# Row maxima handed on as two bf16 levels instead of three, in an attention kernel with a cross part and a causal part

**Profile.** How to read it: one execution, slowest core, us unless ns; L and a number is a source line. 1 busy time by engine, 2 the same in 40 slices (tenths; PEclk the granted TensorE clock), 3 DMA queues, 4 the chain that set the end, 5 groups by cost and what they waited for, 6 DMA issues and landing times.

```text
span 445.3 us, 9319 instructions
## 1 busy us (share of the span) xinstructions
PE 373.1 (84%) x3206; PEld 173.8 (39%) x3206; DVE 358.7 (81%) x945; ACT 265.5 (60%) x620; POOL 167.3 (38%) x298
## 2 busy tenths in 40 slices
PE   4547598899899988899899698879899998999674
PEld 2322223344344433344333333444445544455231
DVE  5578578999989899988999723669999999999941
ACT  2312178877888788877888566535455554555432
POOL 1774314423343234422200011134555555555433
PEclk9998569999999999999999989999999999999965
DMA  4487969967584667645460022022233222332200
GB/s 121 140 167 188 183 142 185 211 144 151 124 186 124 142 138 156 173 110 119 87 149 9 1 53 50 9 56 55 75 91 101 68 67 74 89 90 80 69 25 24
DMA packets 62000, 47.06 MB, mean 106 GB/s; under 512 B 19992, under 2 KB 57322, under 8 KB 61954
## 3 DMA queue, kind: packets, MB, share of 16 engines
q1 hardware_dynamic: 60702, 45.88, 44.1%
q10 hardware_dynamic: 1252, 0.59, 0.4%
HBM read 27.84 MB, written 17.92 MB: 103 GB/s over the span
## 4 chain that ended last, share of the span: by engine, by line
DVE 37%; PE 28%; ACT 12%; issue 9%; POOL 6%; DMA 5%; SPq 3%; ACTq 0%; POOLq 0%; DVEq 0%
DVE neg_max_f L1200 9%; DVE neg_max L1094 8%; ACT probs L904 6%; PE psum L652 6%; PE psum L611 5%; DVE kv_one L1267 3%; POOL qk_f L509 3%; POOL qk_rest L515 2%; PE psum L637 2%; PE psum L592 2%; DVE kv_sel L1261 2%; DVE kf_rows L1172 2%; PE psum L669 2%; ACT qk_levels L850 2%; ACT qk_raw L850 2%
## 5 line engine op out<-in xcount | busy, mean ns | idle before, releaser
L1094 DVE TENSOR_REDUCE neg_max<-psum 128x2 f32<-128x512 f32 x256 | 167.0, 681 | 23.7 <-PE psum L611 22.0
L904 ACT ACTIVATE probs<-psum 128x512 f32<-128x512 f32 x256 | 144.5, 597 | 39.3 <-PE psum L637 37.4
L611 PE MATMUL psum<-stacks 54*128 54x256 bf16 x512 | 94.2, 287 | 25.2 <-ACT probs L904 10.1
L637 PE MATMUL psum<-stacks 57*128 57x256 bf16 x512 | 92.3, 279 | 0.7
L652 PE MATMUL psum<-probs,v_cols 128*32 128x256 f32 x1024 | 82.7, 395 | 1.6 <-ACT pv_out L850 0.5
L611 PEld LDWEIGHTS psum<-stacks 54*128 54x128 bf16 x512 | 33.3, 96 | 88.9 <-issue 43.9
L1200 DVE TENSOR_REDUCE neg_max_f<-psum 128x4 f32<-128x512 f32 x64 | 43.5, 686 | 11.5 <-PE psum L784 11.5
L509 POOL TENSOR_TENSOR qk_f<-qk_raw,mask_all 128x512 f32<-128x512 f32 x16 | 20.3, 1271 | 86.2 <-ACT qk_raw L850 86.2
L540 POOL TENSOR_SCALAR_AFFINE_SELECT probs_f<-probs_f 128x512 f32<-128x512 f32 x64 | 40.8, 649 | 23.2 <-ACT probs_f L959 20.4
L959 ACT ACTIVATE probs_f<-psum 128x512 f32<-128x512 f32 x64 | 36.3, 595 | 6.3 <-PE psum L799 4.0
L637 PEld LDWEIGHTS psum<-stacks 57*128 57x128 bf16 x512 | 31.3, 95 | 9.2 <-ACT probs L904 5.3
(11 more groups left out here) (131 smaller groups left out, 584.5 us busy)
## 6 DMA issues: line engine op xcount, KB each, us to landing
stacks<-pairs SPq DMA_DIRECT2D x32, 384.0 KB
pairs<-qk_levels SPq DMA_DIRECT2D x31, 192.0 KB, 2.2
pairs<-qk_levels SPq DMA_DIRECT2D x31, 128.0 KB, 2.1
qf_levels<-qf_lev SPq DMA_DIRECT2D x32, 96.0 KB, 1.8
qf_stack<-qf_levels SPq DMA_DIRECT2D x16, 192.0 KB, 2.9
xs<-in_x SPq DMA_DIRECT2D x16, 128.0 KB, 3.7
ctx<-in_ctx SPq DMA_DIRECT2D x16, 128.0 KB, 2.3
mask_all<-in_mask_Bx1x_fk SPq DMA_DIRECT2D x16, 128.0 KB, 3.7
```

Source lines behind the costliest of these rows:

```text
L611: last = mm(psum[:, bank_max[b.times(H, h) % len(bank_max)], t * C:(t + 1) * C], stacks[first:first + MAX_X, b.slot(RING), 0, h // 2, t * ...
L637: last = mm(psum[:, bank_exp[h % 2], t * C:(t + 1) * C], stacks[first:first + ROWS_X, b.slot(RING), 1, h // 2, t * P:(t + 1) * P], stacks[ ...
L904: nc.scalar.activation(probs[:, quad % 2, j, :], psum[:, bank_exp[e % 2], :], ACT.Exp)\
L1094: v.tensor_reduce(out=neg_max[:, nxt.slot(), h % 2, h // 2 * PT:(h // 2 + 1) * PT], in_=psum[:, bank_max[nxt.times(H, h) % len(bank_max)], ...
```

**Starting point.**

| what | value |
|---|---|
| median time | 450.59 us |
| the profiled execution: time, span | 447.04 us, 445.3 us |
| busy share of the span: PE, DVE, ACT, POOL | 84%, 81%, 60%, 38% |
| 60 to 240 us (cross steps alone): PE, DVE, ACT busy | 165.11, 163.64, 142.72 us of 180 |
| 290 to 430 us (causal steps alone): PE, DVE, ACT busy | 122.94, 124.62, 71.31 us of 140 |
| granted TensorE clock in those two stretches | 0.99, 0.98 |
| chain that ended last, by engine | DVE 37%, PE 28%, ACT 12%, issue 9%, POOL 6%, DMA 5% |
| maxima of the cross part (L1094, x256), of the causal part (L1200, x64) | 167.0 us, 43.5 us busy |
| the chain between 372 and 400 us, by line | `neg_max_f` 29.5%, `kv_one` 9.6%, `kv_sel` 7.3%, `kf_rows` L1172 7.0% and L1171 6.1%, `maxf_rest` L1031 5.0% |

**Computes.**

```python
# cross part: target and source are read as (channels 128, positions 256), 16 heads of 8 channels
dot = jnp.einsum('bhdt,bhds->bhts', q, k) / math.sqrt(HEAD_DIM)
dot = mask * dot - (1.0 - mask) * NEG
amap = jax.nn.softmax(dot, axis=-1) * mask
out = jnp.einsum('bhts,bhds->bhdt', amap, v)
...
# causal part: 16 heads of 16 channels, k and v of the head that the gate picks for each token
att = jnp.einsum('bhqd,bkd->bhqk', q, k_shared) * (1.0 / math.sqrt(hd))
att = jnp.where(causal[None, None, :, :], att, -jnp.inf)
att = jax.nn.softmax(att, axis=-1)
y = jnp.einsum('bhqk,bkd->bhqd', att, v_shared)
...
x = x + jnp.tanh(g_xattn[0]) * cross(layernorm(x), ctx)
x = x + jnp.tanh(g_ffn[0]) * causal(layernorm(x))
```

**Modification.** The row maxima are split into two bf16 levels in both parts. The second level is the f32 maximum minus the first level, rounded to bf16, written directly; the f32 remainder and the third level are gone. DVE's split goes from four dependent operations to two. The turn reads 64 columns instead of 96 in the cross part and 32 instead of 48 in the causal part, the copies and the DMAs carry as many rows, and the contraction of the second scores is 56 instead of 57 rows (cross) and 98 instead of 99 (causal). Queries, keys and the mask keep three levels. In the cross part both remaining operations come before the first maximum of the step; before, the last two came after it.

```diff
+MAX_LEVELS = 2
-ROWS = MAX_ROW + LEVELS
+ROWS = MAX_ROW + MAX_LEVELS
-    ROWS_X = MAX_X + LEVELS
+    ROWS_X = MAX_X + MAX_LEVELS
-        max_rest = sb("max_rest", [P, 2, HP * PT])
-        max_levels = sb("max_levels", [P, 2, LEVELS, HP * PT], BF16)
-        max_rows = sb("max_rows", [LEVELS * H * PT, P], BF16)
+        max_levels = sb("max_levels", [P, 2, MAX_LEVELS, HP * PT], BF16)
+        max_rows = sb("max_rows", [MAX_LEVELS * H * PT, P], BF16)
-        maxf_rest = sb("maxf_rest", [P, H])
-        maxf_levels = sb("maxf_levels", [P, LEVELS * H], BF16)
-        maxf_rows = sb("maxf_rows", [LEVELS * H, P], BF16)
+        maxf_levels = sb("maxf_levels", [P, MAX_LEVELS * H], BF16)
+        maxf_rows = sb("maxf_rows", [MAX_LEVELS * H, P], BF16)
-                    sp.dma_start(stacks[first:first + LEVELS, b.slot(RING), 0],
+                    sp.dma_start(stacks[first:first + MAX_LEVELS, b.slot(RING), 0],
-            def split_max(part, neg, levels, rest, signal, mark):
-
-                if mark is not None:
-                    chain.passed(mark)
+            def split_max(part, neg, levels, signal, mark):
+
                 if part == 0:
                     return chain.mark(v.tensor_copy(levels[0], neg))
-                if part == 1:
-                    return chain.mark(v.tensor_tensor(rest, neg, levels[0], ALU.subtract))
-                if part == 2:
-                    return chain.mark(v.tensor_copy(levels[1], rest))
-                v.tensor_tensor(levels[2], rest, levels[1], ALU.subtract).then_inc(signal, 1)
+                chain.passed(mark)
+                v.tensor_tensor(levels[1], neg, levels[0], ALU.subtract).then_inc(signal, 1)
...
                 if live(s):
-                    split = split_part(1, split)
+                    split_part(1, split)
                 for h in range(H):
...
-                    if h == 0:
-                        if live(s):
-                            split = split_part(2, split)
-                        if live(s):
-                            split_part(3, split)
...
-                split = split_part(1, split)
-                split = split_part(2, split)
-                split_part(3, split)
+                split_part(1, split)
                 if live(nxt2):
 
                     chain.passed(head)
```

More of the change, by code:

```diff
@@ L177, in flamingo_kernel @@
         qf_stack = sb("qf_stack", [ROWS, RING, H, T], BF16)
-        one_rows = sb("one_rows", [LEVELS, HP * C], BF16)
+        one_rows = sb("one_rows", [MAX_LEVELS, HP * C], BF16)
         neg_max = sb("neg_max", [P, 2, 2, HP * PT])
-        max_rest = sb("max_rest", [P, 2, HP * PT])
-        max_levels = sb("max_levels", [P, 2, LEVELS, HP * PT], BF16)
-        max_rows = sb("max_rows", [LEVELS * H * PT, P], BF16)
+        max_levels = sb("max_levels", [P, 2, MAX_LEVELS, HP * PT], BF16)
+        max_rows = sb("max_rows", [MAX_LEVELS * H * PT, P], BF16)
         probs = sb("probs", [P, 2, GROUPS, PT * C])
@@ L248, in flamingo_kernel @@
         out_written = sem("out_written")
-        MAX_COLS = LEVELS * HP * PT
+        MAX_COLS = MAX_LEVELS * HP * PT
         LEVEL_DMAS = len(Q_RUNS) + len(K_RUNS)
@@ L388, in cross_step @@
                             sp.dma_start(stacks[par * HALF + MAX_X:par * HALF + ROWS_X, :, 1, :, :],
-                                         one_rows[:, :].unsqueeze(1).to_broadcast([LEVELS, RING, HP * C]))\
+                                         one_rows[:, :].unsqueeze(1).to_broadcast([MAX_LEVELS, RING, HP * C]))\
                                 .then_inc(S["ones_in"], DMA)
@@ L623, in turn_max @@
                     pe.wait_ge(S["f_q_copied"], 1)
-                nc.tensor.transpose(psum[0:LEVELS * H * PT, BANK_C, 0:P // 2].bitcast(BF16),
+                nc.tensor.transpose(psum[0:MAX_LEVELS * H * PT, BANK_C, 0:P // 2].bitcast(BF16),
                                     max_levels[:, :, :, :].rearrange("p r l x -> p (r l x)"),
@@ L791, in f_turn_max @@
                 pe.wait_ge(S["f_max_split"], b.times(1, 1))
-                nc.tensor.transpose(psum[0:LEVELS * H, bank_max_f[1], 0:P // 2].bitcast(BF16), maxf_levels[:, :],
+                nc.tensor.transpose(psum[0:MAX_LEVELS * H, bank_max_f[1], 0:P // 2].bitcast(BF16), maxf_levels[:, :],
                                     ident_bf[:, :]).then_inc(S["f_maxT_mm"], 1)
@@ L872, in copy_max @@
                         act.wait_ge(max_in[last.slot()], last.uses(2 * DMA, 2 * DMA))
-                    copy(max_rows[:, :], psum[0:LEVELS * H * PT, BANK_C, 0:P // 2].bitcast(BF16))\
+                    copy(max_rows[:, :], psum[0:MAX_LEVELS * H * PT, BANK_C, 0:P // 2].bitcast(BF16))\
                         .then_inc(S["maxT_copied"], 1)
@@ L975, in causal_step @@
                         act.wait_ge(f_max_in[last.slot()], last.uses(DMA, DMA))
-                    copy(maxf_rows[:, :], psum[0:LEVELS * H, bank_max_f[1], 0:P // 2].bitcast(BF16))\
+                    copy(maxf_rows[:, :], psum[0:MAX_LEVELS * H, bank_max_f[1], 0:P // 2].bitcast(BF16))\
                         .then_inc(S["f_maxT_copied"], 1)
@@ L1073, in split_part @@
                 def split_part(part, mark):
-                    return split_max(part, neg_max[:, s.slot()], [max_levels[:, :, l, :] for l in range(LEVELS)],
-                                     max_rest[:, :, :], S["max_split"], mark)
+                    return split_max(part, neg_max[:, s.slot()], [max_levels[:, :, l, :] for l in range(MAX_LEVELS)],
+                                     S["max_split"], mark)
                 def moments_part(part, b, mark=None):
@@ L1206, in split_part @@
                     if live(nxt):
-                        return split_max(part, neg_max_f[:, :], [maxf_levels[:, l * H:(l + 1) * H] for l in range(LEVELS)],
-                                         maxf_rest[:, :], S["f_max_split"], mark)
+                        return split_max(part, neg_max_f[:, :],
+                                         [maxf_levels[:, l * H:(l + 1) * H] for l in range(MAX_LEVELS)],
+                                         S["f_max_split"], mark)
                 def moments_part(part, mark=None):
```

**Effect.** New time over old: 0.9619, so faster.

The changed kernel takes 434.29 us (median of 4 runs, 432.48 to 438.98), the kernel before 452.23 us in the same comparison (449.83 to 453.97). The ratio is 0.9619, 95% interval 0.9574 to 0.9664: 3.8% faster, some 17 us. The ratio compares fast executions alone: it leaves out the one of 438.98 us, a slow one, so it isn't the quotient of the two medians. The profiled execution took 432.48 us, its span is 430.7 us (before: 447.04 and 445.3).

The account below looks back on a forecast made before the run. VectorE was taken to bound the causal steps; 6.4 us saved there, less some given back against GpSimd, with 0 to 1 us for the cross part, was taken as minus 6: 444.5 us, between 441.5 and 449.

Parts of the forecast that it names:

- What limits a causal step: Causal steps: VectorE sets the pace through maxima, split, `kv_sel`, `kv_one` and `kf_rows`, then TensorE's turn of keys and next scores.
- 0.40 us per step for the split: Causal steps: `kv_sel` starts near 383.07 instead of 383.47 us, 0.40 us sooner; over 16 splits about 6.4 us.
- 0 to 1 us for the cross part: All 16 cross steps: removed work mostly lengthens VectorE's wait for TensorE's scores; 0 to 1 us, narrower turns, copies, transfers included.
- Less some of it given back where VectorE's later operations slide against GpSimd's: Causal steps: part of the 6.4 us is lost since a small subtraction takes 174 or 486 ns; minus 6 taken.
- two more operations falling into such an overlap: Causal steps, strongest way to not faster: 2 x 0.31 us cost against 0.40 saved, plus 3.5 us, 454 us; slower 0.04.
- The sign of the slide: Causal steps: VectorE's later operations sliding against GpSimd's was counted only as giving back some of the 6.4 us.
- One contraction row less is worth nothing: Second scores' contraction: one row less was counted as worth nothing.
- narrower turns next to nothing: Narrower turns, copies and transfers of the maxima: counted within the 0 to 1 us for all 16 cross steps.

**Why the prediction was wrong.**

**The main cause.** The kernel took 434.29 us against 452.23. In the causal part every step became 0.97 us shorter, 8.31 instead of 9.28, and only 0.40 of it is the removed work. The other 0.57 us came from a collision that the 0.40 us undid: VectorE's cast of the keys' remainder had been starting 0.06 us behind a GpSimd subtraction and lasted 0.64 us, until GpSimd was done; now it starts 0.05 us ahead of it and lasts 0.17. A kernel with the old three-level split and a useless ScalarE copy that merely makes GpSimd's subtraction later was 5.8 us faster than the kernel before (444.39 against 450.21), with steps of 8.80 us. The two-level kernel with a useless 0.13 us of VectorE work ahead of the cast was 7.7 us slower than without (441.97 against 434.29, medians of two separate measurements), with steps of 9.03 us. That last number is the sum of the parts: 9.28 less 0.40 for the split plus 0.13 for the added operation is 9.01.

**What limits a causal step: right.** The prediction said that VectorE sets the pace through the maxima, the split, the selection and the key rows. TensorE's turn of the keys did wait for the last key row (0.57 us idle, released by it). After the change that wait is gone and the chain, as the profile follows it, runs through TensorE from one step's scores to the next turn of keys. But that turn still starts 0.05 us behind VectorE's last key operation (371.18 and 371.23 us), as it did before (387.26 and 387.31), and right as TensorE gets free. Both engines' lists now take the same 8.31 us, so work taken off one of them alone may bring nothing more; no run here tried it.

**0.40 us per step for the split: right.** `kv_sel`, VectorE's first operation behind the split, was said to start 0.40 us sooner; the time from the start of the split's cast to `kv_sel` fell from 1.03 to 0.61 us. Only 13 of the 16 steps counted lie back to back, where it makes 5.2 us instead of 6.4.

**0 to 1 us for the cross part: right.** With two levels in the cross part alone the kernel was not measurably faster (ratio 1.0027, 0.9995 to 1.006), and with two levels in the causal part alone it had the gain (0.9643, 0.9588 to 0.9699). In the cross steps VectorE's wait for TensorE's scores grew from 0.30 to 0.61 us.

**"Less some of it given back where VectorE's later operations slide against GpSimd's": the step that failed.** The prediction saw that an operation could last 174 or 486 ns depending on GpSimd, and then took that as a danger only: it counted two more operations falling into such an overlap, and none falling out. Two of the later ones were already in it, at 0.64 us each where 0.17 is possible. Their rows lay just below the ones that were read. With that term, 0.57 us a step, the sum would have been about 0.97 x 13 = 12.6 us, and 438 us; the forecast was 444.5 with a lower bound of 441.5, and 434.29 was measured.

**The sign of the slide could have been read too.** GpSimd's subtraction does not follow VectorE step for step: it waits for a ScalarE copy that comes behind a TensorE product, and the product follows the turn of the maxima. Before, that turn started 0.06 us behind the end of VectorE's split (383.54 and 383.60 us); after, it starts 0.30 us behind it (376.33 and 376.63), behind TensorE's turns of outputs instead, so TensorE hands on only a part of VectorE's gain. Measured from the start of a step, GpSimd's subtraction moved ahead by 0.29 us (7.22 to 6.93 us after the first scores' start), the cast by 0.40 us (7.28 to 6.88). The difference of 0.11 us was all that the cast needed. The Trainium skill, page "SBUF — State Buffer", section "Who interferes with whom", says that a VectorE cast in a 2-port mode, and an operation with two SBUF inputs against a GpSimd one that reads SBUF, block fully, and that the order of issue decides who waits. No row names the mode of the cast, but the trace agrees with the rest: held operations end 0.03 us after GpSimd's, and who came first decided between 0.17 and 0.64 us. One step of the kernel with the added VectorE operation, where GpSimd's row starts 0.08 us ahead of the cast's and the cast still got through, shows that the rows' start times don't settle the order that closely.

**"One contraction row less is worth nothing", narrower turns next to nothing: small miss.** With the third row carried along as zeros, the steps were 8.43 us instead of 8.31. The narrower turn lets the product behind it start 0.16 us sooner; that moves GpSimd's subtraction ahead and shortens TensorE's own list, and which of the two counts is not separated. So of the 0.57 us, 0.12 need the narrower turn and 0.45 need only the two operations less. The Trainium skill, page "TensorEngine Tiling (Array Packing)", section "Key Properties", says that changing the tiling mode drains TensorE; a turn of 32 columns ahead of a product of 32 columns might avoid one such change. The 0.17 and 0.01 us fit that. But the change would then fall ahead of the narrow turn, and no cost shows there: a turn of 32 and one of 48 columns both started 0.53 us behind the start of the four 128-column turns ahead of them (376.10 and 376.63 us; 368.03 and 368.56). No run here varied the mode by itself, so the cause of the 0.16 us stays open.

**The rest of the 17 us.** The 13 back-to-back steps of the two traces account for 12.2 us. In the two traces the causal part's start ahead of them is 1.2 us shorter, and what follows the last `kv_sel` is 3.5 us shorter. Some 2.3 us of that are the granted clock (an estimate, 10.10 less 7.81 us): the last interval between two turns of maxima took 10.51 us before at 0.66 of 2.4 GHz, 7.81 us after at the full clock, and 10.10 us at a lowered one in the kernel with the causal part alone changed, whose other steps but one were as long as those of the whole change. The causal part also started 2.3 us later in the trace after (290.6 against 288.3 us); the origin of that stays open, and the sum is the 14.6 us by which the spans differ (12.2 + 1.2 + 3.5 - 2.3). Executions at a like mean clock (0.978 to 0.981) took 448.49 us before and 432.48 and 433.07 us after, 15.7 us less; the medians differ by 17.9 us.

**What to carry to other kernels.**

Before costing a change on VectorE, look for operations on its critical path whose duration differs from that of the same operation elsewhere, and for the GpSimd row beside them: a small cast at 0.64 us where 0.17 is possible is time that a shift of 0.1 us, in either direction and on any engine, can give or take. Count such collisions as a term with two signs, and work out how far each of the two partners moves, since a gain that hangs on 0.05 us can be lost to the next small edit; ordering the work so that the short operation clearly comes first is safer. Work removed in front of a wait for another engine only lengthens the wait.

**What the runs showed of the hardware that was not expected.**

- A useless operation can pay: one ScalarE copy more per step, 0.30 us long, made the kernel faster (444.39 against 450.21 us, ratio 0.9856).
- A VectorE operation that is held by GpSimd shows in the trace as a long one, not as idle time: its start stands where it would have run (0.33 us behind the start of the operation ahead of it, as when it isn't held: 385.61 and 385.94, 378.41 and 378.74), its end 0.03 us after GpSimd's (386.58 and 386.55).
- One program can fall into either order from step to step: with the added VectorE operation, 9.01 to 9.04 us in most steps and 8.42 us in one.
- Behind a turn of 48 columns the following products of 32 columns started 0.17 us later, behind a turn of 32 columns 0.01 us later.
